# Contracting couples of chunks without a lag, and summing moved weights with a reduction

**Trace summary.** One profiled execution on the slowest core, in us unless ns is written; L12 is line 12 of the kernel. 1 busy time (PEld: TensorE's weight loads), 2 busy tenths in 40 slices (PEclk: granted clock), 3 DMA queues, 4 the chain that ended last, 5 costly groups with the idle time before them and its releaser, 6 DMA issues.

```text
span 208.7 us, 11145 instructions
## 1 busy us (share of the span) xinstructions
PE 179.7 (86%) x4998; PEld 151.6 (73%) x4998; DVE 129.6 (62%) x444; ACT 118.4 (57%) x327; POOL 133.9 (64%) x150
## 2 busy tenths in 40 slices
PE   1899999968876887697999899789999597999885
PEld 1555554658775777696999888778999486888774
DVE  4612999989984869669209494783659593801300
ACT  2246878889173748556149475682759473335412
POOL 5777897977777777777777777777777773000000
PEclk9999999997999999999999999999999999999999
DMA  5998000001110111110111110111010110000000
GB/s 129 293 235 214 13 0 13 6 15 18 16 17 16 16 22 16 16 19 16 17 20 19 16 19 16 18 20 16 16 19 18 19 17 16 3 3 3 3 3 0
DMA packets 12499, 7.14 MB, mean 34 GB/s; under 512 B 3346, under 2 KB 12178, under 8 KB 12452
## 3 DMA queue, kind: packets, MB, share of 16 engines
q1 hardware_dynamic: 8356, 4.33, 8.9%
q0 software_dynamic: 4096, 2.11, 6.6%
HBM read 6.43 MB, written 0.00 MB: 31 GB/s over the span
## 4 chain that ended last, share of the span: by engine, by line
PE 62%; POOL 16%; issue 12%; ACT 4%; DVE 3%; DMA 1%; DVEq 0%
PE psum L612 60%; POOL rows L279 16%; PE psum L660 2%; ACT blocks L488 1%; DMA rows<-in_rows,idx 1%; DVE left_space L432 1%; ACT w_sb L503 1%; ACT near_first L508 1%; DVE blocks L289 0%; DVE stems L401 0%; DVE left_space L437 0%; ACT left_space L525 0%; ACT v_square L494 0%; ACT pairs L481 0%; DVE start_row L287 0%
## 5 line engine op out<-in xcount | busy, mean ns | idle before, releaser
L279 POOL DMA_INDIRECT rows<-in_rows,idx x128 | 132.7, 1037 | 40.1 <-issue 38.7
L612 PE MATMUL psum<-blocks,pairs 64*64 64x64 f32 (+1 forms) x2048 | 38.8, 225 | 10.5 <-issue 10.5
L612 PEld LDWEIGHTS psum<-blocks,pairs 64*64 64x64 f32 x2048 | 36.1, 140 | 11.8 <-issue 11.8
L432 DVE COPY left_space<-psum 32x128 f32<-32x128 f32 x64 | 18.2, 284 | 33.8 <-PE psum L612 33.1
L432 DVE COPY w_sb<-psum 32x128 f32<-32x128 f32 x64 | 18.2, 284 | 17.3 <-PE psum L612 16.5
L488 ACT COPY blocks<-stems 32x256 f32<-32x256 f32 x64 | 25.5, 399 | 0.6
L503 ACT COPY w_sb<-psum 32x128 f32<-32x128 f32 x64 | 16.4, 257 | 16.7 <-PE psum L612 16.0
L503 ACT COPY left_space<-psum 32x128 f32<-32x128 f32 x64 | 16.4, 257 | 16.3 <-PE psum L612 15.6
L612 PE MATMUL psum<-w_rest,w_sb 128*128 128x400 f32 x64 | 23.5, 532 | 1.0 <-DVE w_rest L306 1.0
L413 DVE TENSOR_TENSOR pairs<-psum,stems 128x224 f32<-128x224 f32 (+6 forms) x112 | 23.9, 283 | 0.5
L612 PEld LDWEIGHTS psum<-w_rest,w_sb 128*128 128x128 f32 x64 | 12.9, 203 | 11.5 <-issue 2.5
(11 more groups left out here) (80 smaller groups left out, 227.1 us busy)
## 6 DMA issues: line engine op xcount, KB each, us to landing
w_sb<-in_L_rec_W SPq DMA_DIRECT2D x4, 512.0 KB, 6.7
rows<-in_rows,idx POOLq DMA_INDIRECT x128, 2.4
top<-in_W_top SPq DMA_DIRECT2D x2, 512.0 KB
w_space<-in_L_rec_W SPq DMA_DIRECT2D x2, 256.0 KB, 3.8
w_sb<-in_L_rec_W SPq DMA_DIRECT2D x4, 128.0 KB, 6.2
ids_sb<-in_ids SPq DMA_DIRECT2D x1, 64.0 KB, 1.9
dense<-in_dense_ctx SPq DMA_DIRECT2D x1, 32.0 KB, 3.9
top_ctx<-in_W_top SPq DMA_DIRECT2D x1, 32.0 KB
```

Of the source, the lines that this page charges most:

```text
L279: pool.indirect_dma_start(rows[:, c % CT, j * D:(j + 1) * D], None, table, bass.IndirectOffsetOnAxis(idx[:, g:g + 1], 0)).then_inc(gathere ...
L432: last = nc.vector.tensor_copy(fields[k * F:(k + 1) * F], wide_bank[side * SIDE:side * SIDE + F, k])
L612: return nc.tensor.matmul(*args, **kw)
```

**Timings so far.**

| | before |
|---|---|
| median of three runs | 211.87 us (211.47 to 213.57) |
| profiled execution, its own time | 210.5 us |
| its span | 208.7 us |
| TensorE matmuls, busy | 179.7 us (86%), x4998 |
| VectorE, busy | 129.6 us (62%) |
| ScalarE, busy | 118.4 us (57%) |
| GpSimd, busy | 133.9 us (64%) |
| chain of waits | TensorE 62%, GpSimd 16%, issue 12%, ScalarE 4%, VectorE 3% |

**Computes.**

```python
e = stack([tbl_f[ids[:, f]] for f in range(32)], axis=1)     # (512, 32, 32)
x, res = e, []
for W in (W0, W1):                                           # (1024, 128), (4096, 128)
    z = einsum('bhd,bmd->bhmd', e, x).reshape(b, n * prev, k)
    x = einsum('bpd,pj->bjd', z, W)
    res.append(x)
z = sum(concatenate(res, axis=1), axis=-1)                   # (512, 256)
h = relu(concatenate([z, dense_ctx], axis=1) @ W_top1 + b_top1)
h = relu(h @ W_top2 + b_top2)
y = h @ W_top3
```

**Modification.** Sums of two neighbouring chunks now lie side by side, 64 wide, and one contraction covers both (seven couples; the last two chunks are contracted singly). A contraction follows the form of the chunk that completes the couple; chunks 0 to 3 form the exception, whose two couples follow the forms of chunks 3 and 4. From chunk 3 on, far sums are copied before the fields and near sums before the squares, and the terms are contracted in that order. Eight chunks' sums are kept as before (four couples). The three steps of a tower now stand together. The moved near weights are reduced over a pair in one view in place of an addition of two views.

```diff
+X2 = 2 * X
+NP = NC // 2
+KEPT = CT
...
+        EARLY = 3
+
+        def sums_in_turn(c):
+
+            if c < 2 * EARLY - 1:
+                return c - EARLY, c - EARLY + 1
+            if c < NC - 2:
+                return c // 2, c // 2 + c % 2
+            return c - NC + 2 + NP - 1, c - NC + 2 + NP
+
+        def tower_in_turn(c):
+            return {6: 0, 8: 1, 12: 2}.get(c)
...
-                        last = nc.vector.tensor_tensor(
+                        first, second = left_at(i, j, c), left_at(j, i, c)
+                        by_field = left_at(i, j, c + 1) - first
+                        by_pair = left_at(i + 1, j + 1, c) - first if n > 1 else 0
+                        last = nc.vector.tensor_reduce(
                             moved_near[:, c:c + nc_, row:row + n],
-                            left_view(i, j, c, (((0, 0, 1), nc_), ((1, 1, 0), n) if n > 1 else ((0, 0, 0), 1))),
-                            left_view(j, i, c, (((0, 0, 1), nc_), ((1, 1, 0), n) if n > 1 else ((0, 0, 0), 1))),
-                            ALU.add)
+                            view(left, first, (by_field, nc_), (by_pair, n), (second - first, 2)),
+                            mybir.AxisListType.X, ALU.add)
...
             def save_far(c):
-
-                if c >= KEPT:
-                    dve.wait_ge(parts_summed, c - KEPT + 1)
+                if c // 2 >= KEPT:
+                    dve.wait_ge(parts_summed, c // 2 - KEPT + 1)
                 dve.wait_ge(far_formed, c + 1)
+                far = chunk_of(far_t, c).rearrange("p h (r x) -> p h r x", r=2)
+                if c >= EARLY:
+                    nc.vector.tensor_copy(far, far_bank).then_inc(far_saved, 1)
...
-            for c in range(3, NC):
-                save_far(c - 1)
+            save_far(EARLY - 1)
+            for c in range(EARLY, NC):
                 turn_rows(c)
                 form_products(c)
-            save_far(NC - 1)
+                save_far(c)
...
+                act.wait_ge(near_formed, c + 1)
+                near = chunk_of(near_t, c)
+                for r in range(2):
+                    nc.scalar.copy(near[:, :, r * X // 2:(r + 1) * X // 2], near_bank[r]).then_inc(near_saved, 1)
+                if c >= EARLY:
+
+                    act.wait_ge(far_saved, c + 1)
+                    save_squares(c)
...
+            for c in range(EARLY, NC):
+                save_near(c)
+                if c < NC - 1:
+                    for _ in form_blocks(c + 1):
+                        pass
+                first, last = sums_in_turn(c)
+                for n in range(first, last):
+                    save_parts(n)
+                t = tower_in_turn(c)
+                if t is not None:
+                    save_x(t)
+                    for step in range(3):
+                        tower_step(step, t)
...
+            def sum_chunks(n):
+
+
+                if n:
+                    pe.wait_ge(parts_saved, n)
+                if n < NP - 1:
+                    c, width, own = 2 * n + 1, X2, slice(0, X2)
+                else:
+                    c, width = NC - 2 + n - (NP - 1), X
+                    own = slice(c % 2 * X, (c % 2 + 1) * X)
+                kept = c // 2 % KEPT
+
+                def sum_terms(k, sums, weights, at):
+                    for f in range(weights.shape[1]):
+                        part = (at + f) * width % P
+                        last = mm(ps_parts[part:part + width, k, :], sums[kept][:, f, own], weights[:, f, :],
+                                  start=(at + f) * width < P, stop=True, skip_group_check=True)
+                    return last
+
                 pe.wait_ge(far_saved, c + 1)
+                sum_terms(1, far_t, v_far, 0)
                 pe.wait_ge(near_saved, (c + 1) * 2)
+                sum_terms(1, near_t, v_near, HALF)
                 pe.wait_ge(fields_saved, c + 1)
+                sum_terms(0, field_t, w0_sb, HALF + F)
                 pe.wait_ge(squares_saved, c + 1)
...
+                sum_terms(1, square_t, v_square, HALF + F + F4).then_inc(parts_summed, 1)
...
+            added = 0
+            for c in range(EARLY, NC):
                 form_chunk(c)
-            add_parts(NC - 2)
-            tower_step(2, T - 2)
-            sum_chunk(NC - 1)
-            add_parts(NC - 1)
+                first, last = sums_in_turn(c)
+                t = tower_in_turn(c)
+                for n in range(added, first if t is None else 2 * t + 2):
+                    add_parts(n)
+                    added = n + 1
+                for n in range(first, last):
+                    sum_chunks(n)
+                if t is not None:
+                    for step in range(3):
+                        tower_step(step, t)
+            add_parts(NP)
```

More of the change, by code:

```diff
@@ L43 @@
 SLOTS = 2
-KEPT = 2 * CT
+X2 = 2 * X
+NP = NC // 2
+KEPT = CT
 HPB = BANK // J
@@ L80, in build @@
         fold = sbuf("fold", [P, X])
+        fold2 = sbuf("fold2", [P, X2])
         w0_space = sbuf("w0_space", [P, 2 * F * F])
@@ L90, in build, with couples, chunk_of @@
         left = left_space[:, 0:F * LW]
-        near_first = sbuf("near_first", [P, CT * F * X])
+        near_first = sbuf("near_first", [P, KEPT * F * X])
         w1_flat = w1_sb[:, :, :].rearrange("p h j -> p (h j)")
[L94 to L99, removed]
+        def couples(flat, start, rows):
+            return [flat[:, start + n * rows * X2:start + (n + 1) * rows * X2].rearrange("p (h x) -> p h x", x=X2)
+                    for n in range(KEPT // 2)]
+        near_t = couples(near_first, 0, F) + couples(left_space, 0, F)
+        far_t = couples(w0_space, 0, HALF) + couples(left_space, F * P, HALF)
         at = (F + HALF) * P
-        field_t = chunks(w1_flat, 0, F4) + chunks(left_space, at, F4)
-        square_t = chunks(w1_flat, F4 * P, SQUARED) + chunks(left_space, at + F4 * P, SQUARED)
+        field_t = couples(w1_flat, 0, F4) + couples(left_space, at, F4)
+        square_t = couples(w1_flat, F4 * P, SQUARED) + couples(left_space, at + F4 * P, SQUARED)
+        def chunk_of(sums, c):
+            return sums[c // 2 % KEPT][:, :, c % 2 * X:(c % 2 + 1) * X]
         at += (F4 + SQUARED) * P
@@ L324, in _ @@
             nc.vector.tensor_reduce(fold[:, :], ident[:, :].rearrange("p (u x) -> p x u", x=X),
+                                    mybir.AxisListType.X, ALU.add)
+            nc.vector.tensor_reduce(fold2[:, :], ident[:, :].rearrange("p (u x) -> p x u", x=X2),
                                     mybir.AxisListType.X, ALU.add).then_inc(fold_ready, 1)
@@ L424, in save_far @@
             def save_far(c):
-                if c >= KEPT:
-                    dve.wait_ge(parts_summed, c - KEPT + 1)
+                if c // 2 >= KEPT:
+                    dve.wait_ge(parts_summed, c // 2 - KEPT + 1)
                 dve.wait_ge(far_formed, c + 1)
+                far = chunk_of(far_t, c).rearrange("p h (r x) -> p h r x", r=2)
+                if c >= EARLY:
+                    nc.vector.tensor_copy(far, far_bank).then_inc(far_saved, 1)
                 for side in range(QPC):
-                    fields = side_of(field_t[c % KEPT], side)
+                    fields = side_of(chunk_of(field_t, c), side)
                     for k in range(F // F4):
@@ L434, in save_far @@
                 last.then_inc(fields_saved, 1)
-                dve.wait_ge(squares_saved, c + 1)
-                nc.vector.tensor_copy(far_t[c % KEPT].rearrange("p h (r x) -> p h r x", r=2), far_bank
-                                      ).then_inc(far_saved, 1)
+                if c < EARLY:
+                    dve.wait_ge(squares_saved, c + 1)
+                    nc.vector.tensor_copy(far, far_bank).then_inc(far_saved, 1)
             turn_rows(0)
@@ L496, in save_near, with save_squares @@
             def save_near(c):
-                if c >= KEPT:
-                    act.wait_ge(parts_summed, c - KEPT + 1)
-                act.wait_ge(far_formed, c + 1)
+                if c // 2 >= KEPT:
+                    act.wait_ge(parts_summed, c // 2 - KEPT + 1)
+                if c < EARLY:
+                    act.wait_ge(far_formed, c + 1)
+                    save_squares(c)
[5 more added lines that the diff above has]
+                    act.wait_ge(far_saved, c + 1)
+                    save_squares(c)
+            def save_squares(c):
                 for side in range(QPC):
-                    squares = side_of(square_t[c % KEPT], side)
+                    squares = side_of(chunk_of(square_t, c), side)
                     for k in range(F // F4):
@@ L505, in save_near, with save_parts @@
                 last.then_inc(squares_saved, 1)
[L506 to L514, removed]
+            def save_parts(n):
+                act.wait_ge(parts_summed, n + 1)
+                if n:
+                    act.wait_ge(x_summed, n)
                 nc.scalar.copy(parts, ps_parts).then_inc(parts_saved, 1)
             def save_x(t):
-                act.wait_ge(x_summed, (t + 1) * CT)
```

(37 more changed lines are left out.)

**Effect.** The edit cost 11.0% of the run time.

| | before | after |
|---|---|---|
| median | 212.72 us (four runs, 211.47 to 217.9) | 236.0 us (234.85 to 241.11) |
| profiled execution | 210.5 us, span 208.7 us | 235.56 us, span 233.8 us |
| granted TensorE clock, mean | 0.992 | 0.89 |
| TensorE matmuls | x4998 | x4074 |

The change made the kernel slower: ratio 1.110, 95% interval 1.099 to 1.121, and 236.0 us lies outside the range of 207 to 221 us that the prediction gave. Executions more than 1.5% above the fastest of their kernel are left out of every ratio here, but not of the medians.

A forecast was written before the change was run, and what follows sets the result against it. The chain of waits was taken as 60% TensorE and 12% issue. Chunk 15's form at 199.5 us (190.3 before) plus 15 us to the end gave 214.5 against 208.7 us; 216 us was expected, range 207 to 221.

The forecast's parts named there:

- odd step of 10.5: Step of an odd chunk, which completes a couple: 10.5 us, with an even step 18.9 a couple, against two of about 8.5.
- A couple's contraction costs what two chunks cost.: Contraction on TensorE: two 64-column matmuls run side by side, so a couple costs about 7.2 us, twice 3.6.
- The rival in which 64-column matmuls also take 30 ns each: Contraction: a couple costs 3.6 us, every step about 8.4, time near 204 us; no separate chance given, faster overall 0.23.
- The folds: After contractions: seven of sixteen folds at 0.6 us go, saving some 4 us.
- After an even chunk TensorE idles for some 5.7 us, steps are 8.4 and 10.5 us, a tower adds 6.5.: Lost lag: the next form waits for ScalarE and VectorE; even step 8.4 us, odd 10.5; tower adds 6.5 three times.
- Idle time costs its own length, and matmuls keep their durations.: TensorE throughout: never written in the prediction; all matmuls were priced from rows at a granted clock of 1.00.
- The reduction changes VectorE by between nothing and 3 us before chunk 2.: Moved near weights: the reduction reads as many elements as the 28 additions (4.39 us); change between nothing and 3 us.
- The stretched gathers may shorten, off the path.: Gathers stretched to 7.2 and 5.9 us beside VectorE's additions may shorten, without counting on the path.
- Only one contraction stands behind the last form, 15 us to the end instead of 18.4.: End of kernel: one contraction behind chunk 15's form, 15 us to the end instead of 18.4.
- The 14.9 us of a tower step: Even step of 8.4 us plus a tower put behind the next blocks, some 6.5 us, three times.

**Why the prediction had the direction and missed the size.**

The prediction said slower, 216 us with a range of 207 to 221; the kernel took 236.0 us against 212.7. The main cause of the loss is that the new order opens long idle stretches of TensorE, and above all that the granted clock was then half: with nothing changed but useless matmuls put into five such stretches, the kernel took 222.1 us, 13.9 of the 23.3 us less.

Steps from the start of one chunk's form to the next, in us, worked out from the starts of the forms in the timelines ("filled" is the kernel with useless matmuls; its profiled execution took 225.25 us against a median of 222.06, so the column shows less than the whole gain). Only the 9.9 of chunk 3 is not written in the prediction: it is its odd step of 10.5 less a fold of 0.6, and completes its sum:

| steps | as predicted | changed kernel | filled |
|---|---|---|---|
| start of chunk 3's form | 65.1 | 69.3 | 69.2 |
| chunk 3 | 9.9 | 12.8 | 10.2 |
| chunks 6, 8, 12 (with a tower) | 44.7 | 50.7 | 43.8 |
| chunks 10 and 14 (even, without) | 16.8 | 17.4 | 16.8 |
| chunks 4, 5, 7, 9, 11, 13 | 63.0 | 66.1 | 64.6 |
| chunk 15's form to the end | 15.0 | 17.5 | 18.8 |
| sum (span) | 214.5 | 233.8 | 223.4 |

- *A couple's contraction costs what two chunks cost.* Right: 7.13 us against the 7.2 forecast. 64 matmuls took 3.66 us with 64 columns and 1.95 us with 32, which fits half as many running side by side (the mean of a single one is 273 ns at either width). The rival in which 64-column matmuls also take 30 ns each did not happen: they took 57. (Its steps of 8.4 us add up to a span of 200.4 us, somewhat less than the 204 that it named.) The folds fell from 10.0 to 5.9 us (4.6 and 1.3), as forecast.
- *After an even chunk TensorE idles for some 5.7 us, steps are 8.4 and 10.5 us, a tower adds 6.5.* About right in length. The chain of near copies, squares and blocks on ScalarE (1.07, 2.14, 1.62 us) was read from the rows before and kept its lengths; behind chunk 10 TensorE idled 4.86 us and the step took 9.0 us, the even step of chunk 14 took 8.35, the step of chunk 4 took 10.4, and with the stretches filled three tower steps took 43.8 us against 44.7.
- *Idle time costs its own length, and matmuls keep their durations.* This is the step that failed. It was never written down; all matmuls were priced from rows at a granted clock of 1.00. In idle stretches of 4.2 to 4.9 us the granted clock fell to 0.50 (1.2 GHz); behind them 16 tower matmuls took 3.78 us in place of 2.05, and a form's 128 pairs 3.76 us in place of about 2.1. By the kernel with the stretches filled, a term of 13.9 us was missing, over twice the slowdown that the sum held (214.5 against 208.7 us). The trace of the kernel before had shown the price: behind idle pieces of 0.9 and 0.8 us around 45 us the clock was granted at 0.63 and 0.52 from 46 to 50 us, and 128 pairs took 3.63 us there. That stretch lay ahead of the part that was costed.

```profile
46.00:48.00 2.00, 2.00 (x90) 0.63 0.09 21
48.00:50.00 2.00, 2.00 (x79) 0.52 0.11 16
...
46.49 3.63 PE L612 MATMUL psum<-blocks,pairs 64*64 64x32 f32 x128
```

- *The reduction changes VectorE by between nothing and 3 us before chunk 2.* The size was low and the sum took nothing for it. 56 reductions took 12.64 us against 8.85 for the additions, 3.8 us more, on an engine without a pause in that stretch, so chunk 3's form came 4.2 us later. With the additions put back alone the kernel took 232.8 us, 3.2 less.
- *The stretched gathers may shorten, off the path.* Right. Between 20 and 45 us 16 gathers were issued in place of 11, and chunk 2 waited for VectorE instead (its transposes at 49.67 us, at 46.39 before).
- *Only one contraction stands behind the last form, 15 us to the end instead of 18.4.* The gain was 0.9 us: 17.5 us. In that stretch 32 tower matmuls took 5.46 us in place of 3.84, at a clock that fell to 0.71. With additions, filled stretches and the tower's input copied earlier, the clock was 1.00 there, the 32 took 3.84 us again, and the end took 15.8 us: the same missing step as above.

The 14.9 us of a tower step were forecast, but only the runs showed how much of them is order: with the additions back and the stretches filled, copying the tower's input ahead of the next chunk's blocks took the kernel from 221.1 to 215.7 us, which is still 1.8% above the kernel before (ratio 1.018, 1.002 to 1.033); what makes up the rest is open. Two rivals fell. With a couple's 64-wide contraction cut into halves, one behind every form, the kernel took 226.4 us, so the width is not what costs most. With the reduction undone it stayed at 232.8. What the missing lag costs by itself is not settled: with every chunk contracted alone and at once the kernel took 229.2 us, 8 us more than was expected if only the couples were at fault, but its late steps were shorter than the changed kernel's (92.2 us with two towers against 112.0 with three, for nine chunks) and its first three longer. Also open is how much the reduction costs once the clock holds (1.0 us by the medians, 3.5 by two profiled spans, both above their medians).

**What to carry to other kernels.**

Merging two contractions into one of twice the width saves no matmul time where the narrow ones already ran side by side; it only turns work spread over all steps into lumps. Before one lets TensorE wait some microseconds for another engine, the matmuls behind the wait should be priced at the lower clock too, from a stretch of the trace where it was granted. A copy that a waiting TensorE needs belongs ahead of the work for the next chunk in its engine's order.

**What was not expected of the hardware.**

Work of no use made the kernel faster: 79 matmuls in five idle stretches, 4.2 to 4.9 us long without them, took it from 236.0 to 222.1 us. Once down, the clock could stay down through the next work: in the tower of chunk 12 two sets of 16 matmuls in a row took 3.79 and 3.76 us. It also fell at places where no long idle stretch stood, to 0.50 behind a wait of 1.94 us when a couple was contracted in halves, and to 0.77 behind a filled stretch. In the kernel before it fell to 0.52 behind idle pieces of 0.9 and 0.8 us early on, and stayed at 1.00 through pieces of up to 1.7 us later. These runs do not show what decides it there. In the Trainium skill, the page "TensorE: Matmul & The Clock Gate" (What's actually happening) says that an idle array is held at 1.2 GHz, half the full clock; by the dips to 0.50 behind idle stretches the traces agree.

The reduction over pairs reads as many elements as the addition of two views and writes as many, and took 226 ns each on average (12.64 us by 56) where the addition took 158 ns. Gathers of GpSimd were not stretched beside it. From the timeline of GpSimd of the kernel after, the gathers beside VectorE's additions of moved far weights (23.03 to 25.1 and 38.36 to 42.8 us) and, in the middle line, beside reductions:

```profile
24.00 1.97 POOL L301 DMA_INDIRECT rows<-in_rows,idx  x1 [0.30 <-issue]
...
27.52 0.95 POOL L301 DMA_INDIRECT rows<-in_rows,idx  x1 [0.30 <-issue]
...
39.36 4.23 POOL L301 DMA_INDIRECT rows<-in_rows,idx  x1 [0.30 <-issue]
```

Beside the additions of before two gathers took 7.21 and 5.88 us. The Trainium skill's page "SBUF — State Buffer" (Who interferes with whom) says that a reduction never contends with GpSimd on this chip; the 0.95 us agree. The same section says that an operation of VectorE with two inputs in SBUF contends with an instruction of GpSimd that reads SBUF, and also that a probe saw operations on two tensors not stall transfers. A gather reads its indices from SBUF, and the 7.21 us fit the first. With the additions put back alone, the gathers of the first such stretch took 3.78 and 2.65 us. But two beside 14 other additions (33.20 to 35.44 us in the kernel before) took 1.05 and 1.24 us, and no run shows what tells the cases apart.

Idle time of TensorE under issue from 62 us on fell from 16.3 us to 4.8 us with the change, which the prediction had not seen; no run isolates its cause or what it was worth.
